# A second weight flag read inside the down product, batch 2's result on VectorE with a plain store, and the last quotient by chunk

### What is the reference?

```python
den  = df + db - ek + euk
base = sigmoid(r) * ((nf + nb - ekv + euk * vf) / maximum(den, 1e-08))
y    = base * (0.8 + 0.2 * tf)              # the bi-directional recurrence, r = x
g    = einsum('th,ih->ti', y, gate_w) * gate_s
u    = einsum('th,ih->ti', y, up_w) * up_s
hdn  = silu(g) * u
out  = x + einsum('ti,hi->th', hdn, down_w) * down_s
```

### What does the change do?

The second flag is computed ahead of batch 1's sums and read by TensorE behind the first two hidden tiles of batch 0's down product; the branch comes ahead of its last tile. Batch 2's result is made by VectorE, with x added from SBUF, and stored plainly on SyncE's queue; ScalarE's scaling and GpSimd's accumulating DMA for that batch are gone, and the copy of x into the output covers two batches in place of three. For the last batch the logarithm, the exponential (now into SBUF) and `y_hi` are made in two chunks, and the leading products go chunk by chunk instead of tile by tile.

```diff
@@ sync
-            sp.dma_start(out[:, 0:B - 1], x_in[:, 0:B - 1]).then_inc(x_out_s, 16)
+            sp.dma_start(out[:, 0:B - 2], x_in[:, 0:B - 2]).then_inc(x_out_s, 16)
...
-            sp.wait_ge(res_s, 1)
-            sp.dma_start(out[:, B - 1, 0], res[:, 0]).then_inc(out_last_s, 16)
+            sp.wait_ge(res_s, HC)
+            sp.dma_start(out[:, B - 2], res[:, B % 2]).then_inc(out_s, 16)
+            sp.wait_ge(res_s, HC + 1)
+            sp.dma_start(out[:, B - 1, 0], res[:, (B - 1) % 2, 0]).then_inc(out_last_s, 16)
@@ gpsimd
-            result(B - 2)
@@ scalar
+            def reciprocals_last():
+                b = B - 1
+                act.wait_ge(den_s, b + 1)
+                for c in range(HC):
+                    nc.scalar.activation(lnd[:, b % 2, c], den[:, b % 2, c], ACT.Ln, bias=guard[:, 0:1]).then_inc(ln_s, 1)
+                for c in range(HC):
+                    act.wait_ge(ln_s, b + c + 1)
+                    nc.scalar.activation(rec_last[:, c], lnd[:, b % 2, c], ACT.Exp, scale=-1.0).then_inc(rec_s, 1)
...
             for j in range(NJ):
                 silu(B - 1, j)
-            scale_down(B - 2)
             for j in range(ON_POOL, NJ):
                 h_lead(B - 1, j)
-            act.wait_ge(res_s, HC)
-            act.dma_start(out[:, B - 1, 1], res[:, 1]).then_inc(out_last_s, 16)
+            act.wait_ge(res_s, 2 * HC)
+            act.dma_start(out[:, B - 1, 1], res[:, (B - 1) % 2, 1]).then_inc(out_last_s, 16)
@@ vector, quotient_parts
-                nc.vector.scalar_tensor_tensor(y_hi[:, p], rec[:, :, :], REC_CAP, bonus[:, p],
-                                               ALU.min, ALU.mult).then_inc(yhi_s, 1)
-                dve.wait_ge(yhi_s, b + 1)
+                for c0, c1 in ((0, 1), (1, HC)) if b == B - 1 else ((0, HC),):
+                    dve.wait_ge(rec_s, b + 1 + c0)
+                    nc.vector.scalar_tensor_tensor(y_hi[:, p, c0:c1], of[:, c0:c1], REC_CAP, bonus[:, p, c0:c1],
+                                                   ALU.min, ALU.mult).then_inc(yhi_s, 1)
+                dve.wait_ge(yhi_s, b + (HC if b == B - 1 else 1))
@@ vector
-            def result():
+            def result(b):
                 for c in range(HC):
-                    dve.wait_ge(dn_s, B + c)
-                    nc.vector.scalar_tensor_tensor(res[:, c], down_bank(B - 1, c), col(C_DS + c), x[:, B - 1, c],
+                    dve.wait_ge(dn_s, b + 1 + (c if b == B - 1 else 0))
+                    nc.vector.scalar_tensor_tensor(res[:, b % 2, c], down_bank(b, c), col(C_DS + c), x[:, b, c],
                                                    ALU.mult, ALU.add).then_inc(res_s, 1)
...
+                if b == 1:
+                    weigh(1)
                 sums(b)
                 if b == 1:
                     gated(1)
-                    weigh(1)
...
             tail_rest(B - 1)
-            result()
+            result(B - 2)
+            result(B - 1)
@@ tensor
+            def gate_up_last(w_gu, as_read):
+                for c in range(HC):
+                    pe.wait_ge(yhi_s, B + c)
+                    for j in range(NJ):
+                        pe.wait_ge(hdn_s, NJ * (B - 2) + j + 1)
+                        for s in range(2 if j < NF else 1):
+                            nc.tensor.matmul(gu[j][:, s], w_gu[:, c, 2 * j + s], as_read(y_hi[:, (B - 1) % 2, c]),
+                                             start=s == 0 and c == 0, stop=False)
+                pe.wait_ge(ylo_s, B)
...
-                down_whole(0)
+                down_whole(0, NJ, NF)
                 gate_up(1, w_gu, as_read)
...
-                gate_up(3, w_gu, as_read)
+                gate_up_last(w_gu, as_read)
...
             pe.wait_ge(wd_s, 16)
+            down_whole(0, 2)
             pe.wait_ge(wd_hi_s, 16)
             pe.wait_ge(flag_s, 2)
             rests = pe.value_load(flag_i[0:1, 1:2], min_val=0, max_val=1)
+            down_whole(0, NF, 2)
             with pe.If(rests == 0):
                 program(wgu_hi, wd_hi, as_it_is)
```

More of the change, by code:

```diff
@@ L105, in build @@
         h_lo = sb("h_lo", [P, len(SPLIT), NF, T], F32R)
-        down_scaled = sb("down_scaled", [P, B - 1, HC, T])
-        res = sb("res", [P, HC, T])
+        down_scaled = sb("down_scaled", [P, B - 2, HC, T])
+        res = sb("res", [P, 2, HC, T])
         gu = [ps(f"gu{j}", [P, 2, T]) for j in range(NJ)]
@@ L112, in build @@
         rec = ps("rec", [P, HC, T])
+        rec_last = sb("rec_last", [P, HC, T])
         k_in_s = [sem(f"k_landed{b}") for b in range(B)]
@@ L119, in build @@
         out_last_s = sem("out_stored_last")
-        x_out_s, sum_s = sem("x_in_output"), [sem(f"out_accumulated{b}") for b in range(B - 1)]
+        x_out_s, sum_s = sem("x_in_output"), [sem(f"out_accumulated{b}") for b in range(B - 2)]
+        out_s = sem("out_stored")
         zeros_s, ones_s, guard_s = sem("zeros_ready"), sem("ones_ready"), sem("guard_ready")
@@ L182, in _ @@
             load(x, x_in, 3, x_in_s)
-            sp.dma_start(out[:, 0:B - 1], x_in[:, 0:B - 1]).then_inc(x_out_s, 16)
+            sp.dma_start(out[:, 0:B - 2], x_in[:, 0:B - 2]).then_inc(x_out_s, 16)
             sp.wait_ge(wd_s, 16)
             sp.dma_start(wd_hi[:, :, :].bitcast(F32), wd[:, :, :]).then_inc(wd_hi_s, 16)
-            sp.wait_ge(res_s, 1)
-            sp.dma_start(out[:, B - 1, 0], res[:, 0]).then_inc(out_last_s, 16)
-            for b in range(B - 1):
+            sp.wait_ge(res_s, HC)
+            sp.dma_start(out[:, B - 2], res[:, B % 2]).then_inc(out_s, 16)
+            sp.wait_ge(res_s, HC + 1)
+            sp.dma_start(out[:, B - 1, 0], res[:, (B - 1) % 2, 0]).then_inc(out_last_s, 16)
+            for b in range(B - 2):
                 sp.wait_ge(sum_s[b], 16)
+            sp.wait_ge(out_s, 16)
             sp.wait_ge(out_last_s, 16 * HC)
@@ L367, in _ @@
                 act.preload_act_table_set("natural_log_exp_and_others")
-                reciprocals(b)
+                if b < B - 1:
+                    reciprocals(b)
+                else:
+                    reciprocals_last()
                 if b + 1 < B:
@@ L450, in quotient_parts @@
                 p = b % 2
-                dve.wait_ge(rec_s, b + 1)
+                of = rec_last if b == B - 1 else rec
                 dve.wait_ge(gated_s, b + 1)
@@ L462, in quotient_parts @@
                 dve.wait_ge(rest_s, b + 1)
-                nc.vector.scalar_tensor_tensor(y_lo[:, p], rec[:, :, :], REC_CAP, rest[:, p],
+                nc.vector.scalar_tensor_tensor(y_lo[:, p], of[:, :, :], REC_CAP, rest[:, p],
                                                ALU.min, ALU.mult).then_inc(ylo_s, 1)
@@ L598, in gate_up, with down_whole @@
                         total_lows(1)
-            def program(w_gu, w_dn, as_read):
[L601 to L612, removed]
+            def down_whole(b, tiles, first=0):
+                if b >= 1:
+                    pe.wait_ge(dscaled_s, HC * b)
+                for j in range(first, tiles):
+                    rows = P if j < NF else TAIL
+                    pe.wait_ge(hdn_s, NJ * b + j + 1)
+                    for c in range(HC):
+                        last = nc.tensor.matmul(dn[:, c], wd[0:rows, j, c * P:(c + 1) * P], hdn[0:rows, b % 2, j],
+                                                start=j == 0 and c == 0, stop=j == NF and c == HC - 1)
+                if tiles == NJ:
+                    last.then_inc(dn_s, 1)
@@ new lines, in gate_up_last @@
+            def gate_up_last(w_gu, as_read):
+                for c in range(HC):
+                    pe.wait_ge(yhi_s, B + c)
[5 more added lines that the diff above has]
+                pe.wait_ge(ylo_s, B)
+                for j in range(NJ):
+                    n = 2 if j < NF else 1
+                    for s in range(n):
+                        for c in range(HC):
+                            last = nc.tensor.matmul(gu[j][:, s], w_gu[:, c, 2 * j + s],
+                                                    as_read(y_lo[:, (B - 1) % 2, c]), start=False,
+                                                    stop=s == n - 1 and c == HC - 1)
+                    last.then_inc(gu_s, 1)
@@ L624, in down_part @@
                                             start=start, stop=stop)
-                down_whole(0)
+                down_whole(0, NJ, NF)
                 gate_up(1, w_gu, as_read)
-                down_whole(1)
+                down_whole(1, NJ)
                 gate_up(2, w_gu, as_read)
                 down_whole(2, WHOLE)
-                gate_up(3, w_gu, as_read)
+                gate_up_last(w_gu, as_read)
                 for part, tiles in ((h_hi, range(WHOLE, NF)), (h_lo, range(WHOLE, NF)), (h_hi, (NF,))):
```

### Where does the old version spend its time?

One profiled execution on the slowest core, in us unless ns is written; L12 is line 12 of the kernel. 1 busy time (PEld: TensorE's weight loads), 2 busy tenths in 40 slices (PEclk: granted clock), 3 DMA queues, 4 the chain that ended last, 5 costly groups with the idle time before them and its releaser, 6 DMA issues.

```text
span 67.8 us, 897 instructions
## 1 busy us (share of the span) xinstructions
PE 44.5 (66%) x284; PEld 38.9 (57%) x284; DVE 55.0 (81%) x84; ACT 50.8 (75%) x90; POOL 22.1 (33%) x29
## 2 busy tenths in 40 slices
PE   0030000008997493999999999999999699998100
PEld 0020000006596492887799888599986699986000
DVE  0027999999999999999999999999995994996400
ACT  3438579999999999999987999293999916981000
POOL 3002000005000004999051799995025000963000
PEclk9999999999999999999999999999999999999997
DMA  0698999999989960000006500004700000004830
GB/s 0 177 185 203 414 407 399 417 291 340 267 147 382 433 278 7 0 0 0 0 10 65 89 10 0 0 0 19 126 10 0 0 0 10 0 0 29 177 105 8
DMA packets 3030, 8.48 MB, mean 125 GB/s; under 512 B 464, under 2 KB 720, under 8 KB 3024
## 3 DMA queue, kind: packets, MB, share of 16 engines
q1 hardware_dynamic: 2304, 7.47, 33.4%
q0 software_dynamic: 432, 0.79, 8.9%
q10 hardware_dynamic: 288, 0.14, 0.7%
HBM read 5.12 MB, written 1.84 MB: 103 GB/s over the span
## 4 chain that ended last, share of the span: by engine, by line
PE 38%; DVE 23%; ACT 18%; issue 6%; DMA 5%; POOL 2%; DVEq 1%
PE gu L591 20%; PE dn L608 17%; DVE fwd L411 5%; DMA chan<-chan_in 5%; ACT wjunk L326 4%; DVE ek L420 3%; DVE hdn L473 3%; DVE h_lo L482 2%; ACT lnd L297 2%; ACT L346 2%; POOL h_hi L247 2%; ACT rec L301 2%; ACT sg L310 1%; ACT dk L280 1%; DVE ek L507 1%
## 5 line engine op out<-in xcount | busy, mean ns | idle before, releaser
L608 PE MATMUL dn<-hdn,wd 128*128 128x256 f32 (+1 forms) x64 | 14.9, 385 | 1.2 <-DVE hdn L473 1.2
L608 PEld LDWEIGHTS dn<-hdn,wd 128*128 128x128 f32 (+1 forms) x64 | 11.7, 189 | 3.6 <-DVE hdn L473 1.4
L310 ACT ACTIVATE sg<-gu,gu_scale 128x256 f32<-128x256 f32 (+1 forms) x24 | 10.3, 473 | 3.9 <-PE gu L591 3.9
L591 PE MATMUL gu<-y_hi,wgu_hi 128*128 128x256 f32 x84 | 11.0, 286 | 0.6 <-DVE y_hi L455 0.6
L473 DVE SCALAR_TENSOR_TENSOR hdn<-gu,gu_scale,sg 128x256 f32<-128x256 f32 (+1 forms) x24 | 10.5, 475 | 1.1 <-ACT sg L310 0.9
L591 PEld LDWEIGHTS gu<-y_hi,wgu_hi 128*128 128x128 f32 x84 | 10.3, 189 | 1.8 <-DVE y_hi L455 1.0
L591 PE MATMUL gu<-y_lo,wgu_hi 128*128 128x256 f32 x88 | 11.0, 280 | 0.0
L574 PE MATMUL gu<-y_hi,wgu 128*128 128x256 f32 x8 | 4.0, 654 | 10.3 <-DVE y_hi L455 10.3
L591 PEld LDWEIGHTS gu<-y_lo,wgu_hi 128*128 128x128 f32 x88 | 10.5, 188 | 0.0
L420 DVE TENSOR_TENSOR_SCAN ek<-dk,fwd 128x1028 f32<-128x1028 f32 (+1 forms) x5 | 9.7, 1938 | 0.0
L411 DVE TENSOR_TENSOR_SCAN fwd<-dk,ek 128x1028 f32<-128x1028 f32 (+1 forms) x5 | 9.4, 1872 | 0.3
(11 more groups left out here) (67 smaller groups left out, 72.6 us busy)
## 6 DMA issues: line engine op xcount, KB each, us to landing
wgu<-wgu_in SPq DMA_DIRECT2D x2, 704.0 KB, 8.4
wgu_hi<-wgu SPq DMA_DIRECT2D x2, 704.0 KB, 4.8
k<-k_in SPq DMA_DIRECT2D x4, 256.0 KB, 6.2
x<-x_in SPq DMA_DIRECT2D x4, 256.0 KB, 7.9
wd<-wd_in SPq DMA_DIRECT2D x1, 768.0 KB, 6.6
out<-x_in SPq DMA_DIRECT2D x1, 768.0 KB, 9.0
wd_hi<-wd SPq DMA_DIRECT2D x1, 768.0 KB, 7.5
out<-down_scaled POOLq DMA_DIRECT2D x3, 256.0 KB, 4.5
```

The source lines that it names most:

```text
L310: nc.scalar.activation(sg[0:rows, j], gu[j][0:rows, 0], ACT.Silu, scale=gu_scale[0:rows, b, j:j + 1]).then_inc(sg_s, 1)
L591: last = nc.tensor.matmul(gu[j][:, s], w_gu[:, c, 2 * j + s], as_read(part[:, b % 2, c]), start=first and s == 0 and c == 0, stop=final an ...
L608: last = nc.tensor.matmul(dn[:, c], wd[0:rows, j, c * P:(c + 1) * P], hdn[0:rows, b % 2, j], start=j == 0 and c == 0, stop=j == NF and c = ...
```

### What were the times without the change?

| | before |
|---|---|
| median of 3 runs (lowest to highest) | 69.6 us (69.38 to 69.62) |
| the profiled execution: its own time | 69.65 us |
| the profiled execution: its span in the trace | 67.8 us |
| granted clock of TensorE, as a share of full speed | 0.995 |
| busy, share of the span: TensorE | 44.5 us, 66% |
| busy, share of the span: VectorE | 55.0 us, 81% |
| busy, share of the span: ScalarE | 50.8 us, 75% |
| busy, share of the span: GpSimd | 22.1 us, 33% |
| the chain of waits that ended last: TensorE, VectorE, ScalarE | 38%, 23%, 18% of the span |

### What did the forecast say?

The end was taken as set by TensorE from 27 us on, the last batch's quotient and the last stores. Terms -0.25 - 0.5 + 0.35 - 0.6 = -1.0 us gave 68.6 us, 8 in 10 between 67.8 and 69.5.

### Faster or slower?

The edit saved 1.4% of the run time.

The kernel now takes 68.53 us (median of 4 runs, 68.24 to 68.90) against 69.61 us for the kernel before on the same chip: the ratio is 0.986, with a 95% interval of 0.982 to 0.990. The medians differ by 1.08 us. In the two traced executions the span fell from 67.8 to 66.6 us.

A forecast was written before the change was run, and what follows sets the result against it.

The forecast's parts named there:

- the flag: Batch 0's down product on TensorE: reading the flag later starts it 0.55 us sooner, of which 0.25 us gets through.
- the quotient: Last batch's quotient: by chunk, the first `y_hi` is ready about 0.5 us sooner, just as the preceding down product ends.
- the stores: Last stores at the end: with plain stores the last lands in 3.2 us instead of 3.8, 0.6 us gained.
- the result's cost: VectorE ahead of the last result: 0.88 us more work, only 0.54 us of idleness for it, about 0.35 us lost.
- the slack at batch 1: Batch 1's down product: first hidden tile near 37.95 us, TensorE's start at 38.19; 0.25 us estimated to get through.
- the removal of ScalarE's scaling: Batch 2's result: ScalarE's scaling was not on the path, so removing it gives nothing.

### Why was the prediction right in its sum and wrong in three of its four terms?

The main cause of the gain is that batch 2's accumulating store is no longer in flight when the last stores are issued: the last store lands 2.8 us behind its issue in place of 3.8. With batch 2's result changed alone the kernel took 68.93 us against 69.57, and with nothing changed but that store made plain, on the same queue and at the same moment (x is then left out of that batch), 68.39 us. The prediction said 68.6 us and the kernel takes 68.53, but that it came so close is luck: the flag and the quotient brought 0.45 us less than it said, and the stores and the result's cost came out 0.48 us better.

**The flag: said to bring 0.25 us, brought nothing.** The first half of the step held: the branch hides behind queued products and batch 0's down product starts 0.59 us sooner. The step that failed is the slack at batch 1. The prediction put batch 1's first hidden tile near 37.95 us, set that beside TensorE's start at 38.19 and took the 0.24 us between them for slack. But in both traces TensorE starts about 0.62 us behind the *start* of the first hidden tile, which is 0.47 us for the tile and 0.15 us until TensorE begins. In the kernel before that tile starts at 37.56, so TensorE began as soon as the tile let it. With the flag moved alone the kernel took 69.56 us against 69.57.

**The quotient by chunk: said to bring 0.5 us, brought 0.30.** The mechanism was right and its size was off. ScalarE does both halves of the logarithm before the first half of the exponential, and two halves take 0.91 us where the whole took 0.72, so the first half of `y_hi` can start only 0.03 us sooner after the logarithm's start. What the half exponential won (0.32 us in place of 0.60) was mostly gone by that, and 0.09 us more went between its end and `y_hi`. What is left is that half a `y_hi` takes 0.43 us and a whole one 0.69. The quotient alone brought the kernel to 69.25 us, 0.32 us less. That TensorE would be ready for it was right: it waited another 0.32 us for `y_hi`.

**Batch 2's result on VectorE: said to cost 0.35 us, cost about 0.27.** Right as a mechanism and nearly as a size: VectorE had 0.54 us of idle time for 0.88 us of work, and successive operations overlap a little in the trace (the first results start at 61.65 and take 0.88 us, the next start at 62.44). That the removal of ScalarE's scaling would bring nothing fits: ScalarE was idle 0.20 us before the copies of the last hidden tiles and is idle 1.14 us there now, with the copies still waiting for VectorE.

**The stores: said to bring 0.6 us, brought 1.0.** The accumulating store was named as the cause, which the plain store confirmed; the term was mis-sized. In the 7 us from 60 to 67 us, the 0.26 MB of batch 2's store took 28.0% of the 16 DMA engines' time when accumulated and 9.2% when stored plainly. The last store, issued on another queue, has to share the engines with that. The Trainium skill's page DMA: Bandwidth & Descriptors, section "Issuing engines are not separate DMA queues", says that transfers started from the scalar, sync and GpSimd engines run on the same 16 DMA engines and interleave there; the trace agrees, with 3.8 us against 2.7 us for a store of ScalarE's queue when only the operation of one on GpSimd's queue differs. Whether the accumulation's packets hold the last store up themselves or through an instruction fetch that they delay is not shown; the last part has what the traces say of it.

### What carries over to other kernels?

Look at what is in flight when the last store is issued, on any queue: an accumulating store of an earlier batch may cost the last one a microsecond, and making the sum on a compute engine can be worth it even when that engine is on the path (here about 0.27 us paid, 0.8 to 1.0 us won). When a chain is cut into chunks, put the chunks in the order in which the first can go all the way through, and count what the smaller operations cost: here the two halves of the logarithm, both done first, gave back most of what the half exponential won; no run tried the other order. Before an engine's start is moved, find who releases its next stage, and measure slack from the releaser's start to the follower's start in the trace, so that the time until the follower begins is in it.

### What did the runs show that was not expected?

The last packets of the last two stores come one at a time. The DMA queues of the kernel before, from 65.4 to 67.0 us (the first line is the engines' busy share in 40 slices):

```profile
DMA  0000000000200100101002001000000000000000
...
DMA packets 18, 0.02 MB, mean 10 GB/s; under 512 B 2, under 2 KB 18, under 8 KB 18
q1 hardware_dynamic: 9, 0.01, 3.2%
q10 hardware_dynamic: 9, 0.01, 1.5%
```

And those of the kernel whose only change is the plain store, from 65 to 66 us:

```profile
DMA packets 14, 0.01 MB, mean 12 GB/s; under 512 B 2, under 2 KB 14, under 8 KB 14
q10 hardware_dynamic: 9, 0.01, 2.4%
q1 hardware_dynamic: 5, 0.00, 1.8%
```

Each store has 144 packets, 9 for each of 16 engines, and the stragglers of the kernel before are 9 of SyncE's store (q1) and 9 of ScalarE's (q10) and nothing else. This reads as one DMA engine that lags behind the others, after an instruction fetch (q8): one packet that takes 1.8 us, from 64.01 to 65.84 by the packet records, and the first straggler comes at 65.8. The Trainium skill's page DMA: Bandwidth & Descriptors, section "Why a DMA increments its semaphore by 16 and not by 1", says that the engines finish independently and that only the full count means that all data has landed; one late engine would then hold up the whole store, and the trace agrees in that the landing follows these last packets. The straggling tail is there without the accumulation too, but over by 66 us.

The packet and landing records tie the end of the kernel to that fetch more closely:

| | fetch, start to end | last store lands | behind the fetch's end |
|---|---|---|---|
| before | 64.01 to 65.84 us | 67.34 us | 1.50 us |
| the flag moved alone | 64.24 to 65.45 us | 66.95 us | 1.50 us |
| batch 2's store made plain alone | 63.33 to 64.58 us | 66.08 us | 1.50 us |
| batch 2's result on VectorE alone | 63.36 to 64.59 us | 66.71 us | 2.12 us |
| the whole change | 63.06 to 63.99 us | 66.12 us | 2.13 us |

In the last two kernels SyncE's queue has batch 2's store in flight as well. With the accumulating store the fetch starts 0.5 to 1.0 us behind the issue of the last store (63.50 before, 63.22 with the flag alone), without it ahead of that issue. 30 of the 32 counts of the last two stores are in at 65.92 us before and at 65.26 with the plain store, so the accumulation holds up the other packets too, but the end itself follows the fetch in all five traces. That fits an accumulation that delays the fetch and, behind it, one engine's share of the last stores. It is an argument from the traces and not shown as the cause: the records do not name the engine, and no run moved the fetch alone.
